# Two long attentions: order of the first scores, exp table, second factor turn, and unread products

**Profiler page.** How to read it: one execution, slowest core, us unless ns; L and a number is a source line. 1 busy time by engine, 2 the same in 40 slices (tenths; PEclk the granted TensorE clock), 3 DMA queues, 4 the chain that set the end, 5 groups by cost and what they waited for, 6 DMA issues and landing times.

```text
span 549.1 us, 12411 instructions
## 1 busy us (share of the span) xinstructions
PE 509.8 (93%) x5002; PEld 328.9 (60%) x5002; DVE 365.3 (67%) x904; ACT 295.4 (54%) x380; POOL 116.4 (21%) x201
## 2 busy tenths in 40 slices
PE   9989999999988999988999999999899799999888
PEld 4856666568734666764555477845475256667566
DVE  3943463786777879857658999265566978793253
ACT  4678897334455786851527791231221647868411
POOL 2311220107688859102000210001000000000000
PEclk9999999999979999999999999999999999999999
DMA  7746659077240000000135840008911700000000
GB/s 195 179 109 151 166 126 394 4 219 205 52 146 2 2 3 1 2 2 2 69 126 233 333 197 0 1 35 234 237 43 32 313 1 3 2 2 2 1 2 4
DMA packets 20428, 52.62 MB, mean 96 GB/s; under 512 B 6361, under 2 KB 15434, under 8 KB 19402
## 3 DMA queue, kind: packets, MB, share of 16 engines
q1 hardware_dynamic: 19956, 50.91, 30.4%
q0 software_dynamic: 416, 0.92, 0.6%
HBM read 34.99 MB, written 14.71 MB: 91 GB/s over the span
## 4 chain that ended last, share of the span: by engine, by line
PE 54%; DVE 29%; ACT 6%; issue 4%; POOL 3%; DMA 1%; SPq 1%; DVEq 0%; ACTq 0%
PE psum L1509 7%; PE psum L1495 5%; PE psum L1483 4%; PE psum L2035 3%; PE psum L877 3%; PE psum L328 3%; PE psum L886 2%; PE psum L3310 2%; PE psum L3285 2%; ACT ring L1624 2%; DVE l1x_tops L1734 2%; PE psum L546 2%; PE psum L1451 2%; PE psum L2062 2%; DVE l3x_tops L1704 2%
## 5 line engine op out<-in xcount | busy, mean ns | idle before, releaser
L328 PE MATMUL psum<-ones 128*128 128x512 f32 (+3 forms) x196 | 75.0, 495 | 0.3 <-ACT experts L1235 0.3
L269 POOL TENSOR_TENSOR rstd<-rstd,minus_half 64x1 f32<-64x1 f32 x20 | 11.1, 557 | 281.8 <-DVE rstd L277 281.8
L1624 ACT ACTIVATE ring<-psum,l1x_gain_columns 128x1024 f32<-128x1024 f32 x49 | 51.4, 1116 | 14.6 <-PE psum L1495 14.5
L1624 ACT ACTIVATE ring<-psum,l3x_gain_columns 128x1024 f32<-128x1024 f32 x49 | 51.4, 1116 | 14.4 <-PE psum L1495 14.3
L993 ACT ACTIVATE ring<-psum,l0x_key_scale 128x1024 f32<-128x1024 f32 x49 | 51.9, 1115 | 5.2 <-PE psum L877 3.7
L1509 PE MATMUL psum<-ring,values 128*32 128x128 f32 x1568 | 53.2, 276 | 0.7 <-ACT ring L1624 0.7
L328 PEld LDWEIGHTS psum<-ones 128*128 128x128 f32 x196 | 33.2, 190 | 27.2 <-issue 24.5
L1509 PEld LDWEIGHTS psum<-ring,values 128*32 128x32 f32 x1568 | 39.6, 109 | 11.1 <-ACT ring L1624 7.3
L1734 DVE TENSOR_REDUCE l3x_tops<-psum 128x1 f32<-128x448 f32 x64 | 36.1, 618 | 8.9 <-PE psum L1483 8.8
L1734 DVE TENSOR_REDUCE l1x_tops<-psum 128x1 f32<-128x448 f32 x64 | 36.1, 618 | 8.8 <-PE psum L1483 8.8
L877 PE MATMUL psum<-l0x_Q_stack,wide 96*128 96x256 f16 x196 | 28.7, 273 | 3.0 <-ACT ring L993 3.0
(11 more groups left out here) (749 smaller groups left out, 977.7 us busy)
## 6 DMA issues: line engine op xcount, KB each, us to landing
wide<-keys_aside SPq DMA_DIRECT2D x54, 224.0 KB, 3.8
experts<-in_experts SPq DMA_DIRECT2D x1, 4608.0 KB, 13.7
experts<-in_experts SPq DMA_DIRECT2D x1, 4096.0 KB, 15.4
keys_aside<-experts SPq DMA_DIRECT2D x7, 448.0 KB, 3.5
ring<-in_ctx_tiles SPq DMA_DIRECT2D x1, 2352.0 KB, 11.5
scores_aside<-wide SPq DMA_DIRECT2D x2, 1120.0 KB, 4.1
experts<-in_experts SPq DMA_DIRECT2D x1, 2048.0 KB, 10.5
ctx_t<-in_ctx_t SPq DMA_DIRECT2D x3, 672.0 KB, 9.2
```

What stands on the lines that cost most here:

```text
L328: mem.nc.tensor.matmul(mem.psum[:, bank, 0:n * 128], mem.ones[:, :], spread(mem.ones[:, :], 1, [128, n, 128]), start=True, stop=True)
L1624: nc.scalar.activation(probs[:, t % PROBS, :].rearrange("p (b n) -> p b n", b=2), ps[:, pair:pair + 2, :], ACT.Exp, scale=exp_gain[:, :]). ...
```

**Starting point.**

| | before |
|---|---|
| time, median of 3 runs | 549.81 us (548.95 to 552.58) |
| time of the profiled execution | 550.87 us |
| span of the profiled execution | 549.1 us |
| TensorE busy | 509.8 us (93%) |
| VectorE busy | 365.3 us (67%) |
| ScalarE busy | 295.4 us (54%) |
| unread products of `fill` (L328) | 75.0 us busy |
| weighing of values, both attentions (L1509) | 53.2 us busy |
| exponentials, each attention (L1624) | 51.4 us busy |
| granted TensorE clock, mean | 0.994 |
| chain of waits that ended last | TensorE 54%, VectorE 29%, ScalarE 6% |

**Reference program.**

```python
# level 3; level 1 is the same with separate Wk and Wv
q = (jnp.einsum('bld,ed->ble', x, Wq) + bq).reshape(b, l, h, dh)      # 64 queries, 16 heads of 8
kv = (jnp.einsum('bmc,ec->bme', y, Wkv) + bkv).reshape(b, m, h, 2 * dh)  # 6272 keys
k, v = (kv[..., :dh], kv[..., dh:])
scale = 1.0 / jnp.sqrt(jnp.asarray(dh, x.dtype))
att = jax.nn.softmax(jnp.einsum('blhd,bmhd->blmh', q, k) * scale, axis=2)
out = jnp.einsum('blmh,bmhd->blhd', att, v).reshape(b, l, d)
return jnp.einsum('bld,ed->ble', out, Wo) + bo
```

**Patch.** At level 1 the second even part comes ahead of the first odd one; at level 3 the parts go strictly in turn, even and odd. From part 3 on, level 3 computes the first and third products of even parts twice, as those of odd parts were at both levels. ScalarE takes one exponential that is not used ahead of the maxima. The factor turns of the two saved chunks are separated: the first stays in the group of tiles 39 and 40, the second moves to the group of tiles 45 and 46, and at level 1 VectorE does pieces 4 to 7 for the other layer between the scaling of the first chunk and that of the second (before: piece 4 ahead of both, 5 to 7 behind both). The counts of unread products change in six places.

```diff
-    first = sorted(((n, s) for n in range(2 * MAX_SUPERS[0]) for s in range(2)),
-                   key=lambda part: 2 * part[0] + 3 * part[1] if part[0] else part[1])
+    if level == 1:
+        first = [(0, 0), (1, 0), (0, 1), (2, 0), (1, 1), (3, 0), (2, 1), (4, 0), (3, 1), (5, 0), (4, 1), (5, 1)]
+    else:
+        first = [(n, s) for n in range(2 * MAX_SUPERS[0]) for s in range(2)]
...
+    first_factors, second_factors = group_of[starts[-1] + 4], group_of[KT_TILES - RING - 1]
...
-                        for _ in range(2 if s == 1 and g % 2 == 0 and n >= TWICE_FROM else 1):
+                        for _ in range(2 if (s == 1 or level == 3) and g % 2 == 0 and n >= TWICE_FROM else 1):
                             last = nc.tensor.matmul(ps[:, s * G + g, 0:HALF],
...
-                def turn_factors():
+                def turn_factors(c):
 
                     pe.wait_ge(*dve_done.at("factor_rows"))
-                    for c in range(N_CHUNKS - 1):
-                        if c:
-                            pe.wait_ge(saved_then_scaled, N_CHUNKS - 1 + c)
-                        for b in range(2):
...
+                    if c:
+                        pe.wait_ge(saved_then_scaled, N_CHUNKS - 1 + c)
+                    for b in range(2):
...
                 pe.wait_ge(*first_read(first[-1][0], 0, 0))
-                keep_on(14)
+                keep_on(22)
                 for n in range(STEPS):
                     pe.wait_ge(tree, n + 1)
                     keep_on(3)
                 turn_top(0)
-                fill(mem, pe, 512, 0)
+                fill(mem, pe, 384, 0)
                 scores(0)
                 scores(1)
...
-                    if group[0] == starts[-1] + 4:
-                        turn_factors()
+                    if i == first_factors:
+                        turn_factors(0)
+                    if i == second_factors:
+                        turn_factors(1)
                     for t in group:
                         weigh(t)
+                fill(mem, pe, 256, 0)
 
                 pe.wait_ge(*dve_done.at("weighed"))
...
+                nc.scalar.activation(spent[:, :], ident[0:1, 0:1], ACT.Exp)
                 second_half_of_top(0)
...
                     if level == 1:
-                        mem.state_kernel.dve(dve, [2, 3, 4])
+                        mem.state_kernel.dve(dve, [2, 3])
                     dve.wait_ge(saved_then_scaled, N_CHUNKS - 1)
                     for c in range(N_CHUNKS - 1):
+                        if c == 1 and level == 1:
+                            mem.state_kernel.dve(dve, [4, 5, 6, 7])
+                            mem.state_kernel.ready = dve_done.at("weighed")
                         dve.wait_ge(factors_turned, c + 1)
...
-                    if level == 1:
-                        mem.state_kernel.dve(dve, [5, 6, 7])
-                        mem.state_kernel.ready = dve_done.at("weighed")
                     dve.wait_ge(pv_done, KT_TILES)
...
-                heads.pe(pe, "V", lambda count: early.pe(pe, count), (3, 1, 1))
+                heads.pe(pe, "V", lambda count: early.pe(pe, count), (3, 1, 1), (640, 256, 0))
...
-                fill(mem, pe, 2304, 2)
+                fill(mem, pe, 2688, 2)
                 pe.wait_ge(*dve_done.at("film_out"))
```

More of the change, by code:

```diff
@@ L1264, in stage_long_attention @@
     chunk_of = [k for k in range(N_CHUNKS) for _ in range(starts[k], ends[k])]
-    first = sorted(((n, s) for n in range(2 * MAX_SUPERS[0]) for s in range(2)),
-                   key=lambda part: 2 * part[0] + 3 * part[1] if part[0] else part[1])
+    if level == 1:
+        first = [(0, 0), (1, 0), (0, 1), (2, 0), (1, 1), (3, 0), (2, 1), (4, 0), (3, 1), (5, 0), (4, 1), (5, 1)]
+    else:
+        first = [(n, s) for n in range(2 * MAX_SUPERS[0]) for s in range(2)]
+    assert len(first) == 4 * MAX_SUPERS[0]
     taken, copied = ([part for part in first if part[1] == s] for s in range(2))
@@ L1357, in stage_long_attention @@
         saved = sb("saved", [C, max(1, N_CHUNKS - 1), 4 * T])
-        zeros16 = sb("zeros16", [1, 4 * T], BF16)
+        zeros16, spent = sb("zeros16", [1, 4 * T], BF16), sb("spent", [1, 1])
         OT = sb("OT", [C, 2, T])
@@ L1465, in turn_top @@
                         last.then_inc(top_turned, 1)
-                def turn_factors():
+                def turn_factors(c):
                     pe.wait_ge(*dve_done.at("factor_rows"))
-                    for c in range(N_CHUNKS - 1):
-                        if c:
-                            pe.wait_ge(saved_then_scaled, N_CHUNKS - 1 + c)
-                        for b in range(2):
[L1474 to L1478, removed]
+                    if c:
+                        pe.wait_ge(saved_then_scaled, N_CHUNKS - 1 + c)
+                    for b in range(2):
+                        last = nc.tensor.matmul(
+                            ps[:, FACTORS_BANK, b * 128:(b + 1) * 128],
+                            factor_rows[:, c, 4 * b:4 * b + 4, :].rearrange("p i r -> p (i r)"), ident,
+                            start=True, stop=True)
+                    last.then_inc(factors_turned, 1)
                 def later_scores(number, n, at, g, s):
```

**Outcome.** The edit saved 1.1% of the run time.

| | before | changed | ratio (95% interval) |
|---|---|---|---|
| first measurement, median | 550.95 us (4 runs, 548.95 to 552.58) | 544.95 us (4 runs, 543.42 to 545.69) | 0.9889 (0.9845 to 0.9933) |
| second measurement, median | 550.2 us (7 runs, 549.86 to 550.77) | 544.1 us (4 runs, 543.7 to 545.59) | 0.9898 (0.9880 to 0.9916) |
| profiled execution, its own time | 550.87 us | 545.69 us | |
| its span | 549.1 us | 543.9 us | |
| TensorE busy | 509.8 us | 514.8 us | |

The kernel is 1.1% faster, 6 us. TensorE is busier by 5.0 us because it computes more unread products; ScalarE and VectorE do the same work as before within 1.3 us.

A forecast was written before the change was run, and what follows sets the result against it. TensorE and VectorE were taken to alternate on the path in both long attentions, VectorE's maxima pacing the starts. 2.5 - 1.0 + 0.5 + 0.2 + 1.6 + 0.8 = 4.6 us, less 0.6, gave 4.0 us less: 545.8 us, range 543.2 to 549.0.

The forecast's parts named there:

- The factor turns: Last chunk: with the second turn last, ScalarE idles less behind TensorE; 1.6 us won at level 1, 0.8 at level 3.
- The order at level 1: Start of level 1 attention: second even part earlier feeds VectorE while ScalarE copies values; 2.5 us back, 3.5 if clock holds.
- The eight more unread products ahead of the tree of the maxima: Ahead of the tree: eight last 1.6 us; they fit at level 3, and cost 1.0 us at level 1.
- The early table load: Table load moved earlier: hides 1.28 us, but ScalarE then waits for the first scores, so 0.5 us won.
- The shorter fill: Fill shorter by 128 columns: gives 0.1 us at each level.
- The 0.6 us taken off for overlap: Whole sum: 0.6 us subtracted from 4.6 us for terms that overlap.
- The way to the other side: Start of either attention: clock falls for longer and all 22 unread products land on the path, 3 us more: 550.5 us.

**Why the prediction was right in direction and too small in size.**

The forecast was 545.8 us, 4.0 us less, with a range of 543.2 to 549.0; the kernel took 544.95 us, 6.0 us less, and 6.1 us less when it was measured again. The time lies in the range, but a gain of over 1% had been given a chance of 0.25, and one within 1% a chance of 0.70. The main cause is two waits removed. Moving the second factor turn to the end, with VectorE's other work between, is worth 3.6 us: with both turns together again the changed kernel was only 0.4% faster than the kernel before (547.35 against 549.97 us; the ratio is 0.9960) instead of 1.0 to 1.1%, its two attentions took 3.6 us longer, and ScalarE waited 2.38 and 1.56 us behind the turns instead of 0.20 and 0.21. Taking the second even part ahead of the first odd one is worth 1.9 us by itself, and about 1 us more goes with fewer clock falls: alone in the kernel before it made 546.96 us of 549.97, and the mean granted clock rose from 0.994 (25 runs) to 0.998 (10 runs).

Step by step:

- **The factor turns, forecast at 1.6 + 0.8 us.** The turn of the second saved chunk's factors moves from beside the first one to near the end, so that ScalarE no longer idles behind TensorE's wait between the two. Right mechanism, too small. I had left 0.5 us of wait for the first turn and charged 0.2 us behind the last exponential. The wait that stayed is 0.20 us at level 1 and 0.21 at level 3, so 2.13 and 1.30 us were won. Behind the last exponential nothing was lost: from its end to the last sum took 0.84 us before (243.13 to 243.97) and 0.83 after (238.80 to 239.63), since ScalarE still ends last there and TensorE takes the second turn in its shadow.
- **The order at level 1 (the second even part ahead of the first odd one), forecast at 2.5 us, 3.5 if the clock holds.** Here the reading of the profile failed in one respect. I took the whole surplus of level 1 over level 3, 3.5 us, for waiting that belongs to the old order, the half clock included. The same kernel traced again kept its clock and needed 1.4 us less for the stretch. The order itself gives 1.9 us (19.7 to 17.8). The half clock comes and goes with the old order: it came in two of three traces, and in none of five with the new one, which no longer leaves TensorE idle for 1.01 us while ScalarE copies values. That the 2.5 to 3.5 came near the 3.3 us between the two profiled executions, and near the 3.0 us that the order alone gave by the medians, is in part luck: it is a sum of a sure part and a chance part that I had not told apart.
- **The eight more unread products ahead of the tree of the maxima, charged at 1.0 us for level 1 and nothing for level 3.** Right: from the tree's start to the turn of the maxima the time grew from 3.1 to 4.2 us at level 1, and at level 3 they fill a wait of 1.81 us that stands there with 14. What I left out is that unread products may give something back. With all of them as before, the kernel took 545.16 us against 544.10 beside it and its mean clock was 0.9935 against 0.996, so the 1.1 us saved in that stretch was lost again elsewhere; with four runs each and overlapping intervals, that the unread products are the reason is not shown.
- **The early table load, forecast at 0.5 us.** Right: from the turn of the maxima to the first exponential 2.55 us became 2.02 at level 1. (At level 3 there was no load in that stretch before, and it took 2.01 us.) The load of 1.28 us is hidden whole, but 0.78 us of wait for the scores comes to light. The Trainium skill, ScalarE: Activation LUTs, section "What ACT_TABLE_LOAD costs", gives about 1283 ns for the load, and this trace agrees with its 1.28 us.
- **The shorter fill, forecast at 0.1 us for each level.** Wrong: 0. With 512 columns and with 384, the first exponential comes 2.02 us after the turn of the maxima; the scores wait for the queries' last rows (ScalarE's copy of 0.59 us), not for the fill.
- **The 0.6 us taken off for overlap.** Wrong: the stretches lie one behind the other and their gains add up. 1.9 - 1.1 + 0.5 + 2.1 + 1.3 gives 4.7 us, and the two attentions of the changed kernel are 4.7 us shorter than those of before traced at full clock (182.4 against 187.1 us). The misses partly cancelled: the turns gave 1.0 us more than forecast and the overlap 0.6, the order alone 0.6 less and the fill 0.2 less.
- **The way to the other side, a longer clock fall at the start of either attention and all 22 unread products on the path.** It did not come: in all five traces with the new order the clock was 1.00 at the level 1 start, and of the 22 products 1.1 us reached the path. At level 3 the twelve maxima spread over 13.0 us before and after.

What lifts 4.7 to 6.0 us is most likely the clock. About 1 us of it is in the order alone, as said. Runs of equal mean clock differ by less than 6.0 us: at 0.994, 11 runs of before have a median of 549.9 us and 3 of the changed kernel 545.6; at 0.997, 8 runs of before have 548.9 and 3 of the changed kernel 544.4. That is 4.3 and 4.6 us, near the 4.7 of the traces, though the runs are of more than one measurement and few. Averaged, the mean clock is 0.994 and 0.993 in the 25 and 7 runs of before, and 0.9956 in the changed kernel's eight. Against it stands that none of these eight reached 1.000, while the changed kernel with the old order did in 4 of 10 and the kernel of before with the new order in 5 of 10, and that the two second traces are 6.2 us apart although before was at full clock in its own: 1.9 us of this lie ahead of the first maximum of level 1. That fewer falls pay for the last 1.3 us is likely, then, and not shown.

**What to carry to other kernels.**

Where one engine waits for another in the middle of a step that a third engine feeds on, ask first whether the second half of that step can go to the end of the loop: here it was worth more than everything at the start of the stage, and the wait it removed could be read from one row. Before a stretch at half clock is counted as the price of the code in it, trace the same kernel again, and count as sure only what both traces show. Unread products must be counted against the wait they fill: 22 fit at level 3, where 14 leave a wait of 1.81 us, and the same 22 cost 1.1 us at level 1.

**What the hardware showed that I had not expected.**

- The granted clock fell to 0.50 after short gaps near the kernel's start. In the changed kernel's first trace TensorE was busy for 1.45 and 1.05 us of two stretches of 2 us, and the clock fell behind them (the first four lines); in the trace of before it was busy for 2.00 and 1.72 us there, and the clock held (the last two):

```profile
10.00:12.00 2.00, 1.45 (x14) 1.26 (x12) 1.41 (x4) 0.98 (x2) 0.55 (x1) 1.00 1.02 226
12.00:14.00 2.00, 1.05 (x10) 0.46 (x10) 1.28 (x8) 0.42 (x2) 0.00 (x0) 1.00 1.09 213
14.00:16.00 2.00, 1.80 (x11) 1.74 (x12) 1.50 (x5) 1.15 (x2) 0.00 (x0) 0.74 0.89 179
16.00:18.00 2.00, 2.00 (x11) 2.00 (x11) 1.94 (x8) 0.72 (x1) 0.93 (x3) 0.50 1.19 267
...
10.00:12.00 2.00, 2.00 (x14) 1.54 (x13) 1.83 (x6) 0.92 (x2) 0.55 (x1) 1.00 1.00 233
12.00:14.00 2.00, 1.72 (x17) 0.94 (x15) 1.28 (x6) 0.92 (x1) 0.00 (x0) 1.00 0.97 227
```

- The time to the first maximum of level 1, ahead of every edit, differs between traces from 146.9 to 149.5 us, and two traces of the changed kernel differ by 2.1 us. So the kernel alone cannot be blamed for a difference of 2 us in one pair of spans; the stretches between two marks inside the stage repeat to 0.1 us.
- The changed kernel's clock fell near 320 us in both of its traces, in the third cross attention, ahead of the only count that the change alters there; the two traces of before show no fall there. The stretch between the attentions is 0.4 to 0.5 us longer for it. That count (2688 columns for 2304) is not the cause: with it put back, together with all other unread products, the clock fell there too, and with it left at 2688 and both factor turns together it held. The first line is the changed kernel's first trace, the second the one with all unread products as before:

```profile
320.00:322.00 2.00, 2.00 (x12) 2.00 (x11) 2.00 (x3) 2.00 (x4) 0.00 (x0) 0.50 0.00 0
...
318.00:320.00 2.00, 2.00 (x11) 2.00 (x10) 2.00 (x2) 2.00 (x3) 0.00 (x0) 0.50 0.03 11
```

All four traces of kernels with the factor turns separated show this fall, and none of the four with the turns together. Whether that is more than coincidence is open; no run tests it.
